# One load queue, sixteen early products and another share of the weight split in an eight-core post-LN block

## The chip, the cores and the metric

The kernel runs on the 8 cores of one Trainium2 chip, four cores to a die. Each core computes 512 of the 4096 tokens, without exchange between the cores. The metric is device microseconds of the slowest core, as the median of several executions. Traces come from single executions in which every core was recorded; unless another core is named, a row is of core 1, the slowest of the execution shown.

## The reference

```python
x = layernorm(x + attention(x, w_qkv, b_qkv, w_out, b_out))     # x: (4, 1024, 256), 16 heads of 16
x = layernorm(x + ffn(x))
# attention: softmax(q k^T / 4 + mask) v, then w_out. The mask allows a block of 128 tokens to see itself,
#   block 0 sees all, and all see block 0
# ffn: probs = softmax(x @ router_w + router_b); the 8 largest of 64 experts, weights scaled to sum 1
#   routed = sum over experts of weight * (silu(x @ w1[e] + b1[e]) @ w2[e] + b2[e])   # 256 -> 64 -> 256
#   shared = sum over 2 of silu(x @ sw1 + sb1) @ sw2 + sb2                            # 256 -> 512 -> 256
```

## The kernel before

A core gets all 1024 tokens of its batch row as keys, and 512 of them are its queries. All matrix products run in fp16 on pairs of halves: an fp32 tensor is scaled and rounded to a high half, and what the rounding lost is the low half. A product is then three matmuls (high by high, low by high, high by low). So each input has to be split before TensorE can use it: ScalarE makes the high half (`input_high`, L465), VectorE the low half (`input_low`, L626).

**Loads.** SyncE issues five input loads in a fixed order (L367): the first 128 rows of the query and key weights, of the tokens (`xk`, k = 0), then the same for k = 1, then the value and output weights (`wa`, load 4). After them it issues the first two groups of feed-forward weights, 1 MB each (`graw`, L369). ScalarE's own queue issues the two rows of biases (L481), once VectorE has zeroed the buffer, and the three small inputs (`router_w` L482, `b2` L483, `hidden_bias` L484), before ScalarE's first activation.

**Projections.** TensorE waits for the first high halves and multiplies (L898), k = 0 for six outputs (keys and queries of two halves of the heads), then k = 1, each ending with a bias product (L914). The bias halves come from GpSimd (`split_bias`, L411 to L415). ScalarE and VectorE take the six results out of PSUM (`qk_high` L471, `qk_low` L632); ScalarE does so after all eight `input_high` steps and after it has waited for the three small inputs (L487). Values of the keys are 16 pieces (`half_values`, seven matmuls each, L889). `VALUES_AFTER` is a list of how many maxima units go ahead of each piece.

**Attention.** Keys and queries are copied by DMA into stacks (`stack_keys` L345, `stack_queries` L361) that hold a quad of heads; the first stack comes from SyncE's and GpSimd's queues. For each of 4 quads TensorE makes 12 units of score products for the row maxima (`maxima`, L983 and L987), VectorE reduces them (L659), the maxima come back as two rows by DMA (L380, `mrl` the second), and the scores proper (L1030) wait for these rows. ScalarE takes the exponentials (L511), TensorE sums the values (L1056).

**Feed-forward.** 40 chunks of 128 hidden units. Their weights come in 10 groups of 1 MB, each in four pieces of 512 columns, that have to be split as well. GpSimd splits the first `POOL_GROUPS` = 6 groups (`split_group`: L439, L442, L447), and issues the loads of later groups between (L407). The pieces of the other groups are split by ScalarE (`weight_high`, L577) and VectorE (`weight_low`, L784) inside the chunk loop, one piece per chunk from chunk `SPLIT_CHUNK` = 9 on. In the first layernorm VectorE makes the shift of the even tiles with L741, from mean and reciprocal deviation, and ScalarE waits for it (L539).

The lines that set the order of the loads and of the first products:

```python
for n, (is_weight, k, cols) in enumerate(INPUT_LOADS):            # SyncE
    sp.dma_start(dst[:, k, cols], src[:, k, cols]).then_inc(s_in[n], 16)
...
for step in range(OUT_STEP + 1):                                  # ScalarE, after its five loads
    input_high(step)
act.wait_ge(s_small, 3 * 16)
...
pe.wait_ge(s_high, 2)                                             # TensorE's first wait
projection(0, 0, ((0, 0),), True)
```

Of the kernel before, what the change touches and what calls it, by code (L numbers as in the profile page):

```python
# [11 lines left out]
def post_ln_block_kernel(  # L12
# [28 lines left out]
    ALU = mybir.AluOpType  # L41
# [3 lines left out]
    _, KD, L = x_keys.shape  # L45
    _, NT, D = out.shape
    Q = NT * TB
    NB = L // TB
    _, _, E = router_w.shape
    _, NC = hidden_bias.shape  # L50
    NG, _, GW = w_ffn.shape
# [2 lines left out]
    NS = NC - NR  # L54
    TOPK = 8
    PE_GATES = 8
    POOL_GROUPS = 6
    EPS = 1e-5
    _, BW = bias_rows.shape
    B_OUT, B_ROUTER, B_SHARED = 3 * D, 4 * D, 4 * D + E  # L60
# [13 lines left out]
    MAXIMA = 12  # L74
    MAX_RATE = 11

    VALUES_AFTER = [0, 0, 0, 0, 2, 4, 6, 6, 6, 8, 10, 12, 14, 16, 18, 20]
    MAX_LEAD = 24
    ROWS_LAG = 2

# [71 lines left out]
    with ctx:  # L152
# [11 lines left out]
        braw = sb("braw", [128, BW])  # L164
        bpair = sb("bpair", [128, BW], f16)
        ones = sb("ones", [128, Q], f16)
        ones_out = sb("ones_out", [128, TB], f16)
        rwh, rwl = sb("rwh", [128, KD, E], f16), sb("rwl", [128, KD, E], f16)
        bcol = sb("bcol", [128, NC])
# [41 lines left out]
        rwraw = probs[0][:, 0, 0:KD * E].rearrange("p (k e) -> p k e", k=KD)  # L211
        b2raw = probs[0][:, 1, 0:D]
# [6 lines left out]
        bst, mv = sb("bst", [128, NT, 6]), sb("mv", [128, NT, 2])  # L219
        eps = sb("eps", [128, 2])  # L220
        std, rstd, nmr = sb("std", [128, NT]), sb("rstd", [128, NT]), sb("nmr", [128, NT])
# [4 lines left out]
        ps = ctx.enter_context(nc.psum_tensor("ps", [128, 8, 512], f32))  # L226
# [12 lines left out]
        s_bzero = sem("bias_rows_zeroed")  # L239
        s_blo = sem("bias_rows_loaded")  # L240
        s_in = [sem(f"inputs_loaded{n}") for n in range(5)]
        s_small = sem("small_inputs_loaded")
# [9 lines left out]
        s_late = [sem(f"last_ffn_weights_loaded{r}") for r in range(2)]  # L252
        s_whigh, s_wlow = sem("ffn_weight_pieces_high"), sem("ffn_weight_pieces_low")
        s_init = sem("vector_setup_steps")
# [19 lines left out]
        s_std, s_rstd, s_nm = sem("ln1_std"), sem("ln1_rstd"), sem("ln1_shift")  # L274
# [15 lines left out]
        s_n2 = [sem(f"ln2_done{h}") for h in range(2)]  # L290
        s_out = sem("output_stored")
        SETUP_DVE = 5

        evicted = [n + 1 for n in range(len(PROJECTIONS))]

# [14 lines left out]
                        (3, X_HALF[0]), (3, X_HALF[1]), (4, W_COLS[2]), (4, W_COLS[3])]  # L310
        VALUE_STEP, OUT_STEP = 6, 7

        SPLIT_CHUNK = 9
        LAST_PIECES = (NG - POOL_GROUPS) * NP

        def weight_piece(i):

            g, cols = POOL_GROUPS + i // NP, W_PIECES[i % NP]
            return g, graw[g % 2][:, cols], gh[:, g, cols], gl[:, g, cols]
# [43 lines left out]
        @block.sync  # L363
        def _(sp):
            for n, (is_weight, k, cols) in enumerate(INPUT_LOADS):
                dst, src = (wa, w_attn) if is_weight else (xk, x_keys)
                sp.dma_start(dst[:, k, cols], src[:, k, cols]).then_inc(s_in[n], 16)  # L367
            for g in range(2):
                sp.dma_start(graw[g][:, :], w_ffn[g, :, :]).then_inc(s_early[g], 16)  # L369
            stack_keys(sp, 0, s_stk[0])  # L370
            sp.wait_ge(s_qzero, 1)
            stack_queries(sp, 0, s_stk[0], (0,))
            stack_queries(sp, 1, s_stk[1])
            stack_keys(sp, 3, s_stk[3])
            stack_queries(sp, 3, s_stk[3])

            for q in range(NQ - 1):
                sp.wait_ge(s_free, ring_index("rows", q) + 1)
                for j, part in enumerate((mrh, mrl[:, :])):
                    sp.dma_start(qz[KROWS + j:KROWS + j + 1, q, :, :, :], part).then_inc(s_row[q], 16)  # L380


            sp.wait_ge(s_gt32, 1)
            sp.dma_start(gate_rows, gate_t).then_inc(s_grow, 16)
            sp.wait_ge(s_grow, 16)
            sp.wait_ge(s_st, NSTEPS)
            for n in range(PE_GATES // 4, NR // 4):
                if n - PE_GATES // 4 == 4:
                    for g in range(POOL_GROUPS + 2, NG):
                        sp.wait_ge(s_wlow, NP * (g - POOL_GROUPS - 1))  # L390
                        sp.dma_start(graw[g % 2][:, :], w_ffn[g, :, :]).then_inc(s_late[g % 2], 16)
                if n - PE_GATES // 4 >= 4:
                    sp.wait_ge(s_hc, 4 * (n - 4) + 4)
                for a in range(2):
                    rows = gate_rows[8 * n + a:8 * n + 8:2, :]
                    sp.dma_start(spread[n % 4][HALF * a:HALF * a + HALF, :, :],
                                 rows.unsqueeze(0).to_broadcast([HALF, 4, Q])).then_inc(s_spread[n % 4], 16)

            for t in range(NT):
                sp.wait_ge(s_n2[t // 2], t % 2 + 1)  # L400
                sp.dma_start(out[:, t, :], y[:, t, :]).then_inc(s_out, 16)
            sp.wait_ge(s_out, NT * 16)
# [58 lines left out]
        def _(act):  # L461
# [14 lines left out]
                               ps[:, VALUE_BANKS[n], :].rearrange("p (a d) -> p a d", d=HD), ACT.Copy,  # L476
                               scale=1.0 / (SX * SW)).then_inc(s_v, 1)

            act.wait_ge(s_bzero, 1)
            for j in range(2):  # L480
                act.dma_start(braw[64 * j:64 * j + 2, :], bias_rows).then_inc(s_blo, 16)  # L481
            act.dma_start(rwraw, router_w).then_inc(s_small, 16)  # L482
            act.dma_start(b2raw, b2).then_inc(s_small, 16)  # L483
            act.dma_start(bcol[:, :], hidden_bias).then_inc(s_small, 16)  # L484
            for step in range(OUT_STEP + 1):
                input_high(step)
            act.wait_ge(s_small, 3 * 16)  # L487
# [37 lines left out]

            act.wait_ge(s_init, SETUP_DVE)

# [5 lines left out]
            for h in range(2):  # L533
                if h:
                    y_high(0)
                t = 2 * h
# [32 lines left out]
            def weight_high(i):  # L569

                g, raw, high, _ = weight_piece(i)
                if i % NP == 0:
                    if g < POOL_GROUPS + 2:
                        act.wait_ge(s_raw[g % 2], 16 * (g // 2))
                    else:
                        act.wait_ge(s_late[g % 2], 16 * (g // 2 - POOL_GROUPS // 2))
                act.activation(high, raw, ACT.Copy, scale=SW).then_inc(s_whigh, 1)  # L577

            silu(0)
# [30 lines left out]
        def _(dve):  # L610
# [116 lines left out]
            for h in range(2):  # L727
                tiles = slice(2 * h, 2 * h + 2)
                for t in range(2 * h, 2 * h + 2):
                    dve.wait_ge(s_op, t + 1)  # L730
                    dve.bn_stats(bst[:, t, :], attended(t)).then_inc(s_bs, 1)
                for t in range(2 * h, 2 * h + 2):
                    dve.wait_ge(s_bs, t + 1)
                    dve.bn_aggr(mv[:, t, :], bst[:, t, :]).then_inc(s_ba, 1)
                if h == 0:
                    last_features_low(1)
                dve.wait_ge(s_std, h + 1)
                dve.reciprocal(rstd[:, tiles], std[:, tiles]).then_inc(s_rstd, 1)
                dve.wait_ge(s_rstd, h + 1)
                t = 2 * h  # L740
                dve.scalar_tensor_tensor(nmr[:, t:t + 1], mv[:, t, 0:1], -1.0, rstd[:, t:t + 1],  # L741
                                         ALU.mult, ALU.mult).then_inc(s_nm, 1)
                dve.tensor_scalar(y[:, t + 1, :], attended(t + 1), mv[:, t + 1, 0:1], rstd[:, t + 1:t + 2],
                                  ALU.subtract, ALU.mult).then_inc(s_y2, 1)
            for h in range(2):
# [132 lines left out]
        def _(pe):  # L878
# [37 lines left out]

            ALL = slice(0, Q)

            pe.wait_ge(s_high, 2)
            projection(0, 0, ((0, 0),), True)  # L920
            pe.wait_ge(s_high, 3)
# [416 lines left out]
```

## Time and profile before

| | |
|---|---|
| Median of the runs | 206.8 us (lowest 206.24) |
| Profiled execution | 207.8 us |
| Its span, by core | 199.2 to 206.0 us, core 1 the longest |
| Busy on core 1 | TensorE 179.3 us (87%), VectorE 126.2 (61%), ScalarE 107.0 (52%), GpSimd 74.7 (36%) |
| Share of the chain that ended last | TensorE 75%, DMA 11%, VectorE 7% |

The profiled execution took 1.8 us more than its longest span. A share of busy time is a mean over stages: TensorE is without a pause from about 97 us to the end, and waits a good deal before 48 us.

### The profile page before, as it was taken

Reading aid. Unit: us, or ns where it says so; the run is one execution under the profiler, and the core shown is the slowest. Engines: PE = TensorE matmul, PEld = TensorE weight load, DVE = VectorE, ACT = ScalarE, POOL = GpSimd, SP = SyncE. Lnnn points to the kernel's source line nnn. Section 1 sums busy time; section 2 is a strip of 40 time slices with the busy share of each in tenths; the row PEclk is TensorE's granted clock in tenths of the full one; section 3 lists DMA queues with packets and bytes.
Section 4 is the critical chain, followed back from the end, with each engine's and each line's share of the span. In section 5 each row is a group of like instructions: output and inputs, shape, how many; then the busy total and the mean of one; then the engine's idle time right before and its main releaser. Section 6 shows DMA issues by size and latency. Waiting matters only on the chain.

```text
span 206.0 us, 4268 instructions; the slowest of 8 cores (199.2 to 206.0 us)
## 1 busy us (share of the span) xinstructions
PE 179.3 (87%) x1740; PEld 120.8 (59%) x1740; DVE 126.2 (61%) x245; ACT 107.0 (52%) x169; POOL 74.7 (36%) x100
## 2 busy tenths in 40 slices
PE   0088639967999999979999999999999999999990
PEld 0034427534656577858666676666666666666680
DVE  6478916993868531264765256688778644444474
ACT  0363601123765866367966456666668544444442
POOL 8039799997999999910000000000000000000000
PEclk9999966996999999999999999999999999999998
DMA  5896278955041405050001699993844400000003
GB/s 100 108 399 253 65 163 131 103 180 224 13 169 43 180 29 199 11 200 6 0 3 25 153 210 213 212 235 40 283 89 117 90 0 0 0 3 0 0 3 102
DMA packets 8635, 22.43 MB, mean 109 GB/s; under 512 B 1460, under 2 KB 2996, under 8 KB 7336
## 3 DMA queue, kind: packets, MB, share of 16 engines
q1 hardware_dynamic: 6688, 14.79, 31.7%
q0 software_dynamic: 1200, 6.93, 9.8%
q10 hardware_dynamic: 728, 0.44, 0.8%
q8 instruction: 14, 0.23, 0.5%
q14 instruction: 5, 0.04, 0.1%
HBM read 19.11 MB, written 0.66 MB: 96 GB/s over the span
## 4 chain that ended last, share of the span: by engine, by line
PE 75%; DMA 11%; DVE 7%; ACTq 2%; SPq 1%; issue 1%; ACT 1%; DVEq 0%
PE ps L889 54%; DMA bcol<-hidden_bias 6%; PE ps L1030 5%; PE ps L1056 5%; PE ps L983 3%; DMA qz<-mrl 3%; DVE mx L659 3%; DMA qz<-xk 2%; PE ps L1043 2%; PE ps L987 1%; ACTq L482 1%; SPq L361 1%; PE ps L1004 1%; PE ps L1196 1%; DVE rwl L637 1%
## 5 line engine op out<-in xcount | busy, mean ns | idle before, releaser
L889 PE MATMUL ps<-gh,probs 128*128 128x256 f16 x320 | 54.4, 273 | 0.0
L889 PE MATMUL ps<-xh,gh 128*128 128x512 f16 (+1 forms) x172 | 47.8, 364 | 0.7 <-ACT xh L523 0.7
L554 ACT ACTIVATE wa<-ps,bcol 128x512 f32<-128x512 f32 x40 | 27.3, 686 | 34.5 <-PE ps L889 34.5
L889 PE MATMUL ps<-gl,probs 128*128 128x256 f16 x160 | 43.6, 273 | 0.0
L889 PEld LDWEIGHTS ps<-gh,probs 128*128 128x128 f16 x320 | 31.3, 98 | 11.3
L511 ACT ACTIVATE probs<-ps 128x1024 f32<-128x1024 f32 (+1 forms) x24 | 22.4, 953 | 15.1 <-PE ps L1030 11.6
L659 DVE TENSOR_REDUCE mx<-ps 128x2 f32<-128x512 f32 x32 | 20.4, 680 | 11.4 <-PE ps L983 11.4
L447 POOL TENSOR_TENSOR gl<-graw,gh 128x512 f16<-128x512 f32 x24 | 27.0, 1148 | 0.0
L889 PE MATMUL ps<-xh,gl 128*128 128x512 f16 (+1 forms) x86 | 24.3, 364 | 0.0
L889 PEld LDWEIGHTS ps<-xh,gh 128*128 128x128 f16 x172 | 16.6, 98 | 11.2 <-ACT xh L523 1.2
L775 DVE TENSOR_TENSOR probs<-xk,probs 128x512 f16<-128x512 f32 x32 | 21.9, 685 | 0.1
L565 ACT ACTIVATE probs<-xk 128x512 f16<-128x512 f32 x32 | 19.9, 623 | 2.8 <-DVE xk L770 2.8
L770 DVE TENSOR_TENSOR xk<-wa,qz 128x512 f32<-128x512 f32 x16 | 11.1, 691 | 14.4 <-ACT wa L554 14.4
L983 PE MATMUL ps<-ks,qz 128*128 128x256 f16 x64 | 12.8, 306 | 5.5 <-DMA qz<-xk 5.1
L889 PEld LDWEIGHTS ps<-gl,probs 128*128 128x128 f16 x160 | 15.7, 98 | 1.8
L1030 PE MATMUL ps<-qz,ks 128*128 128x64 f16 (+2 forms) x176 | 14.3, 225 | 2.6 <-DMA qz<-mrl 2.6
L898 PE MATMUL ps<-xh,wah 128*128 128x512 f16 (+2 forms) x20 | 5.6, 323 | 10.8 <-ACT xh L465 10.8
L439 POOL TENSOR_SCALAR graw<-graw 128x512 f32<-128x512 f32 x24 | 14.1, 615 | 1.4 <-DMA graw<-w_ffn 1.1
L442 POOL TENSOR_SCALAR gh<-graw 128x512 f16<-128x512 f32 x24 | 14.1, 609 | 0.0
L889 PEld LDWEIGHTS ps<-xh,gl 128*128 128x128 f16 x86 | 8.4, 98 | 8.9
L770 DVE TENSOR_TENSOR xk<-wa,ps 128x512 f32<-128x512 f32 x8 | 5.5, 687 | 11.9 <-PE ps L1196 11.9
L475 ACT ACTIVATE vs<-ps 128x512 f32<-128x512 f32 x4 | 2.4, 597 | 18.4 <-PE ps L889 18.4
(157 smaller groups left out, 270.1 us busy)
## 6 DMA issues: line engine op xcount, KB each, us to landing
graw<-w_ffn POOLq DMA_DIRECT2D x6, 1024.0 KB, 5.5
graw<-w_ffn SPq DMA_DIRECT2D x4, 1024.0 KB, 10.2
qz<-gate_rows SPq DMA_DIRECT2D x8, 512.0 KB, 7.0
ks<-gate_rows SPq DMA_DIRECT2D x4, 512.0 KB, 16.1
xk<-x_keys SPq DMA_DIRECT2D x2, 512.0 KB, 9.1
wa<-w_attn SPq DMA_DIRECT2D x2, 256.0 KB, 6.4
wa<-w_attn SPq DMA_DIRECT2D x1, 512.0 KB, 12.2
ks<-kh SPq DMA_DIRECT2D x2, 256.0 KB, 4.9
```

What stands on the lines that cost most here:

```text
L439: pool.tensor_scalar(src[:, cols], src[:, cols], SW, 1.0, ALU.mult, ALU.mult).then_inc(s_split, 1)
L442: pool.tensor_scalar(high[:, cols], src[:, cols], 1.0, 1.0, ALU.mult, ALU.mult).then_inc(s_split, 1)
L447: pool.tensor_tensor(low[:, cols], src[:, cols], high[:, cols], ALU.subtract).then_inc(s_split, 1)
L511: act.activation(probs[unit % 2][:, 2 * c:2 * c + 2, 0:w], ps[:, score_bank(n, 0):score_bank(n, 0) + 2, 0:w], ACT.Exp, scale=HD**-0.5 / SQ ...
L554: act.activation(hs[c % 4], ps[:, c % U_BANKS, :], ACT.Silu, bias=bcol[:, c:c + 1], scale=1.0 / (SX * SW)).then_inc(s_silu, 1)
L565: act.activation(hh[c % 4], hc[c % 4], ACT.Copy).then_inc(s_hh, 1)
L659: dve.reduce_max(dst, src, axis=AX.X).then_inc(s_free, 1)
L770: dve.tensor_tensor(hc[c % 4], hs[c % 4], gates, ALU.mult).then_inc(s_hc, 1)
L775: dve.tensor_tensor(hl[c % 4], hc[c % 4], hh[c % 4], ALU.subtract).then_inc(s_hl, 1)
L889: last = pe.matmul(dst, s, m, start=start and n == 0, stop=stop and n == len(terms) - 1, skip_group_check=skip)
L983: last = pe.matmul(ps[:, bank, 256 * (t % 2):256 * (t % 2) + 256], qz[:, q, c, e, TB * t:TB * t + TB], keys, start=True, stop=True)
L1030: last = pe.matmul(ps[:, score_bank(n, e), dst:dst + w], ks[:, q, c, TB * i:TB * i + TB], qz[:, q, c, e, src:src + w], start=q < NQ - 1 or ...
```

## The change

Four things change. The biases and the small inputs move from ScalarE's queue to SyncE's: the biases behind the first tokens, the small inputs behind the second tokens, ahead of the value and output weights. TensorE multiplies ones by ones 16 times (512 columns each, into a bank that nothing reads) ahead of its first wait for inputs. Two half-value pieces (4 and 5) move ahead of the first maxima and one (6) from after six units to after four. GpSimd splits five groups, ScalarE and VectorE five, starting one chunk earlier, with SyncE loading three late groups in place of two. The shift of layernorm 1 is written as a product with a per-partition scalar.

```diff
-    POOL_GROUPS = 6
+    POOL_GROUPS = 5
-    VALUES_AFTER = [0, 0, 0, 0, 2, 4, 6, 6, 6, 8, 10, 12, 14, 16, 18, 20]
+    VALUES_AFTER = [0, 0, 0, 0, 0, 0, 4, 6, 6, 8, 10, 12, 14, 16, 18, 20]
+        WARM_UPS = 16
-        SPLIT_CHUNK = 9
+        SPLIT_CHUNK = 8
...
                 sp.dma_start(dst[:, k, cols], src[:, k, cols]).then_inc(s_in[n], 16)
+                if n == 1:
+                    sp.wait_ge(s_bzero, 1)
+                    for j in range(2):
+                        sp.dma_start(braw[64 * j:64 * j + 2, :], bias_rows).then_inc(s_blo, 16)
+                if n == 3:
+                    sp.dma_start(rwraw, router_w).then_inc(s_small, 16)
+                    sp.dma_start(b2raw, b2).then_inc(s_small, 16)
+                    sp.dma_start(bcol[:, :], hidden_bias).then_inc(s_small, 16)
...
-            act.wait_ge(s_bzero, 1)
-            for j in range(2):
-                act.dma_start(braw[64 * j:64 * j + 2, :], bias_rows).then_inc(s_blo, 16)
-            act.dma_start(rwraw, router_w).then_inc(s_small, 16)
-            act.dma_start(b2raw, b2).then_inc(s_small, 16)
-            act.dma_start(bcol[:, :], hidden_bias).then_inc(s_small, 16)
...
-                        act.wait_ge(s_late[g % 2], 16 * (g // 2 - POOL_GROUPS // 2))
+                        act.wait_ge(s_late[g % 2], 16 * ((g - POOL_GROUPS) // 2))
...
-                dve.scalar_tensor_tensor(nmr[:, t:t + 1], mv[:, t, 0:1], -1.0, rstd[:, t:t + 1],
-                                         ALU.mult, ALU.mult).then_inc(s_nm, 1)
+                dve.tensor_scalar(nmr[:, t:t + 1], mv[:, t, 0:1], rstd[:, t:t + 1], -1.0,
+                                  ALU.mult, ALU.mult).then_inc(s_nm, 1)
...
+            pe.wait_ge(s_init, 1)
+            for _ in range(WARM_UPS):
+                pe.matmul(ps[:, 7, :], ones[:, 0:128], ones[:, :], start=True, stop=True)
             pe.wait_ge(s_high, 2)
```

## Rows read from the trace of the kernel before

**Rows 1.** Spans of the cores: us, and mean granted TensorE clock.
```profile
core 0: 201.4 us, clock 0.988
core 1: 206.0 us, clock 0.973
```

**Rows 2.** The chain that ended last: start us, us, what.
```profile
7.16 12.32 DMA bcol<-hidden_bias
...
33.33 1.76 PE ps L889 x21
...
41.48 6.26 DMA qz<-mrl
...
136.01 65.17 PE ps L889 x462
```

**Rows 3.** Timeline to 42 us: start, us, engine, line, out<-in [idle before].
```profile
8.35 1.28 ACT L465 ACT_TABLE_LOAD   x1 [8.35 <-issue]
...
10.85 1.13 PE L898 MATMUL ps<-xh,wah 128*128 128x512 f16 x2 [10.85 <-ACT xh L465]
10.91 1.29 DVE L626 SCALAR_TENSOR_TENSOR xl<-xk,xh 128x512 f16<-128x512 f32 x2
...
11.77 1.06 PE L898 MATMUL ps<-xh,wal 128*128 128x512 f16 x2
...
13.35 1.15 ACT L465 ACTIVATE xh<-xk 128x512 f16<-128x512 f32 x2 [1.47 <-DMA xk<-x_keys]
...
14.01 2.25 DVE L626 SCALAR_TENSOR_TENSOR xl<-xk,xh 128x512 f16<-128x512 f32 x2 [1.21 <-ACT xh L465]
...
14.52 0.38 PE L898 MATMUL ps<-xh,wal 128*128 128x512 f16 x1
...
14.73 0.38 PE L898 MATMUL ps<-xl,wah 128*128 128x512 f16 x1
...
15.80 1.95 POOL L415 TENSOR_TENSOR bpair<-braw,bpair 64x768 f16<-64x768 f32 x1
...
23.55 7.29 SPq L361 DMA_DIRECT2D qz<-xk  x9
...
27.46 2.36 POOL L439 TENSOR_SCALAR graw<-graw 128x512 f32<-128x512 f32 x4
...
29.19 1.01 PE L983 MATMUL ps<-ks,qz 128*128 128x256 f16 x4 [5.08 <-DMA qz<-xk]
...
41.32 0.62 POOL L407 DMA_DIRECT2D graw<-w_ffn  x1
```

**Rows 4.** ScalarE's queue from 10 to 12, then 12 to 14 us: packets, MB, share.
```profile
q10 hardware_dynamic: 11, 0.01, 4.1%
...
q10 hardware_dynamic: 193, 0.13, 19.8%
```

**Rows 5.** Busy time by stretch; its last three columns: granted clock, DMA share, GB/s.
```profile
18.00:20.00 2.00, 2.00 (x17) 1.06 (x16) 1.37 (x2) 0.50 (x2) 1.83 (x3) 1.00 0.34 137
```

**Rows 6.** Timeline of core 0 around its first row maxima.
```profile
26.09 1.01 PE L983 MATMUL ps<-ks,qz 128*128 128x256 f16 x4 [4.66 <-DMA qz<-xk]
...
37.75 0.59 SPq L380 DMA_DIRECT2D qz<-mrl  x1
...
39.95 0.62 POOL L407 DMA_DIRECT2D graw<-w_ffn  x1
...
41.87 0.60 PE L1030 MATMUL ps<-qz,ks 128*128 128x512 f16 x2 [0.44 <-DMA qz<-mrl]
```

**Rows 7.** Timeline in layernorm 1, line 741: core 2, then core 1.
```profile
82.67 2.69 DVE L741 SCALAR_TENSOR_TENSOR nmr<-mv,rstd 128x1 f32<-128x1 f32 x1
...
89.87 0.16 DVE L741 SCALAR_TENSOR_TENSOR nmr<-mv,rstd 128x1 f32<-128x1 f32 x1
```

**Rows 8.** Lines 447 and 577: count, ns minimum/median/maximum, first and last start.
```profile
L447 POOL TENSOR_TENSOR gl<-graw,gh x24: 1141/1147/1168, 32.1 to 86.7; 128x512 f16<-128x512 f32 x24
...
L577 ACT ACTIVATE gh<-graw x16: 612/617/623, 119.6 to 159.3; 128x512 f16<-128x512 f32 x16
```

## The prediction

> **What bounds the kernel now.** I read the spans of the cores first [rows 1]. The cores do the same work, yet core 1 needs 4.6 us more than core 0, and the metric is the slowest core. The chain that ended last comes next [rows 2]. From 136 us on it is one unbroken line of TensorE products; nothing that the change does for ScalarE, VectorE or GpSimd there can show unless it breaks that line. What the change can win lies in the front, where the chain leaves TensorE: it goes through the last of the small inputs, issued at 7.16 and waited for during 12.32 us, until 19.48, and through 6.26 us in which TensorE waits for the rows of maxima. The timeline shows how the front hangs together [rows 3]. ScalarE's first instruction starts at 8.35, when it has issued its five loads. TensorE's first product starts at 10.85. The second half of the tokens arrives at 13.35. The first stack's queries are ready for SyncE at 23.55, and the first maxima start at 29.19 after a wait of 5.08 us. Core 0 starts its maxima at 26.09 [rows 6]: 3.1 of the 4.6 us between the two cores are there already.
>
> **The change, part by part.** The sum is made on core 1 of the profiled execution (206.0 us span, 207.8 in all, 1.0 over the median of 206.8) and taken off the median.
>
> *One queue.* ScalarE loses its issues, so its table load and the first weight halves no longer start at 8.35, and the small inputs no longer bind at 19.48. What is late next is the second half of the tokens, on ScalarE, VectorE and TensorE alike. Its load is issued later than before, as SyncE now waits for VectorE's zeroing and issues the biases between; as it is among SyncE's first loads and still lands only at 13.35, it queues behind the first tokens, and I cost the later issue at nothing (bound: 0 to 2). From 13.35 on, ScalarE needs two token highs, two weight highs and three query and key highs at some 0.58 each, 1.15 for two [rows 3], and two short ones: it is done before 19. VectorE is later: from 14.01 two token lows at 1.29 to 2.25 (the same pair of operations in two places [rows 3]), two weight lows at 1.29, two small ones together about 0.65, three query and key lows at 1.94. That gives 19.2 to 20.1; I take 19.7 for the stack's queries in place of 23.55. TensorE is no bound: at one 512-column product per 0.21 us (the starts at 14.52 and 14.73 [rows 3]), six outputs of three products and a bias product for the second half take some 5 us, and three of them 2.6, from about 15.3. So this edit gives 3.8 us, provided that the way from the queries to the first maxima stays 5.6 us long [rows 3]. Below, it could give 1.0 (the small inputs gone, all else late by the same cause); above, 6 us, were the tokens to land as early as on core 0, whose first maxima are 3.1 earlier.
>
> The wait of SyncE for the zeroing holds the loads behind it, down to the 2 MB of feed-forward weights; ScalarE and TensorE wait for those loads. It lies under the arrival of the first tokens. GpSimd's bias split, now early, moves from beside the second tokens' lows to beside the first ones.
>
> On that, a row first: one and the same small operation of layernorm 1 takes 2.69 us on core 2, where GpSimd is in its subtraction, and 0.16 on core 1 [rows 7]. The Trainium skill's page "SBUF — State Buffer" (section "SBUF: two separate sides") says why: VectorE and GpSimd share a pair of ports as a lock that is held for a whole instruction, and a VectorE operation with two inputs from SBUF loses it to a GpSimd operation that reads SBUF. By that rule the first lows, which TensorE needs, can be held for the bias subtraction. Its price by the rows is one instruction of 1.95 us [rows 3], early, while TensorE still has until 13.35 before it runs dry; I count nothing, and keep 1.95 for the upper end.
>
> *Sixteen products of ones.* They can start once the ones are there, behind two memsets of VectorE, so near 3 us. The first products of before ran at the lower clock: 0.43 us a product at 11.77 (two in 0.85 to the next pair), against 0.21 from 14.5 on [rows 3]; these are 1.2 and 2.4 GHz. At the lower level all the way, 16 products last 6.8 us and end near 9.8, at worst 1 us after the first tokens are split; with a rise as late as before (some 2.6 us after the first product) they end near 8. They save half of 2.6 us of TensorE work, but TensorE waits for the second tokens anyway. Zero, with -1.3 to +1 as bounds.
>
> *Half values.* Before, five pieces lie among the first six units of maxima, three of them as 21 products in 1.76 us [rows 2], 0.59 each. Two move into TensorE's wait for the stack, 1.2 us; I take 1.0, as VectorE's reductions are close behind. Bounds 0 and 1.5.
>
> *The rows of maxima.* On core 1 the second row is issued at 41.48 [rows 2], 0.2 after GpSimd has issued a load of 1 MB at 41.32 [rows 3], and lands 6.26 us later; TensorE stands idle for 2.6 us of that. On core 0 the row goes out 2.2 us ahead of that load and TensorE waits 0.44 us [rows 6]. GpSimd's load follows its first split at 27.46 [rows 3] by a fixed amount of work, and the first split follows the stacks, so the 3.8 us move both; the half values move the row alone by 1.0. The row would go 0.8 us ahead. Between the two cores by proportion this saves some 1.0 us of the 2.6; bounds 0 and 2.6.
>
> *Five groups.* GpSimd's last subtraction starts at 86.7 and six groups are 24 of them [rows 8]; a group is four at 1.15, and eight scalings of 0.59, four in 2.36 [rows 3], 9.3 us. It ends before layernorm 1 in place of inside it. The lock of 2.69 us on core 2 goes, by this and by the new form of the operation, but core 1 had 0.16: nothing on the slowest core. ScalarE and VectorE get four pieces more at 0.62 each [rows 8], under the unbroken products of rows 2; if that cover were gone, 2.5 us. SyncE's third late load waits for 12 pieces, five chunks ahead of its first use.
>
> Sum: 3.8 + 1.0 + 1.0 = 5.8 us, 206.8 to 201.0.
>
> **The rivals.** *The order of the loads doesn't matter.* ScalarE's queue might have been served fairly beside SyncE's, and its transfers late because all were. Then the small inputs land at 19.5 in any queue, and only the half values and the row are left: 206.8 - 2.0 = 204.8. Against it: that queue had issued all by 8.35, yet 11 packets of it moved from 10 to 12 us and 193 in the next two [rows 4], so it stood behind the other. The Trainium skill's page "DMA: Bandwidth & Descriptors" (section "Issuing engines are not separate DMA queues") has the fair version as its rule: loads of all issuing engines interleave on the same 16 DMA engines, and a second issuer saves only issue time. These rows don't agree with it for the first 10 us.
>
> *The stack waits behind the feed-forward weights.* Both are in SyncE's queue. The 2 MB were nearly through at 18 to 20 us [rows 5], and the stack came at 23.55. Now it comes at 19.7, and the keys' parts sooner. If the weights end at 20.5, as the loads ahead of them have grown, the stack's transfers start an average of 1.5 us late, and GpSimd, which issues its own, does not: the row loses its 0.8 us of lead. 206.8 - (3.8 - 1.5) - 1.0 = 203.5. For it: nothing makes the 4.3 MB fewer. Against: core 1 loses only what lies past 19.7.
>
> *Slower: the small inputs hold up the last weights.* ScalarE takes all eight input highs before the first query and key high, so load 4 (value and output weights) is in the way, and it now stands behind three loads of short pieces. Before, its highs were out of the way when ScalarE waited for the small inputs until 19.48. Its two highs cost 1.15 us, so the edit loses from the point at which load 4 lands after 18.3. If the small ones' 12.32 us [rows 2] are their own and not their queue's, load 4 lands near 21: 2.7 us late, the row collides, and only 1.0 of the half values comes back: 208.5.
>
> *Better.* The tokens land as on core 0 on every core, no row meets a load: 6 + 1 + 2.6, 197.2.
>
> **How the numbers follow.** The forecast 201.0 has 60% (198 to 203), the order without effect 12%, the stack behind the weights 13%, the slower case 5%, the better one 10%. At most 2 in 10 may lie outside: the range goes from 196.5, just under the better case, to 206.0, which takes in the rivals at 203.5 and 204.8 and leaves them a part of the 1.95 us of the lock; only the slower case lies out. A measurement of this kernel tells some 2% from no change, 4.1 us, so faster means under 202.7: nine tenths of the forecast, all of the better case and a third of the stack's, 0.68. Slower, over 210.9, is the slower case at its worst: 0.03. The same: 0.29.
>
> **What would show it.** In the profile after: ScalarE's table load starts before 8 us; no wait of ScalarE for the small inputs; products of 0.21 us from the first token product on; the first query issue of SyncE near 19.7 and the first maxima near 25.3 on the slowest core; the second row of quad 0 issued ahead of GpSimd's load, with a wait under 2 us; GpSimd done by 75; the products unbroken from about 92 us to the end and as long as before. I am wrong if the wait for the stack grows by what the splits gain, if load 4 ends ScalarE's wait after 18 us, or if the slowest core stays 4 us behind the others for a reason outside the loads.

## The result, and the profile after

The changed kernel took 204.93 us in the median against 206.56 before; the ratio is 0.9914, with a 95% interval from 0.9886 to 0.9941. The gain is clear of noise, 1.8 us where 5.8 were forecast, but under the 2% that the prediction asks of a faster kernel (202.7 us). Two kernels below (e4 and e9) had a single execution in which no die ran at a lower granted clock; they have a time, but no ratio.

The profiled execution took 205.58 us, 0.65 above the median. Its longest core is another one than before, and the cores lie 7.8 us apart where they lay 6.8 apart. First the spans of three cores.

```profile
core 1: 196.0 us, clock 0.990
...
core 6: 203.8 us, clock 0.973
core 7: 198.8 us, clock 0.987
```

The chain of core 6 (start, us, what) no longer holds the small inputs of [rows 2]. In their place stands load 4. Two waits of the attention's front remain, for the second stack and for the row, with VectorE's reductions of the maxima (`mx`) between them.

```profile
5.50 9.87 DMA wa<-w_attn
...
26.05 4.27 DMA qz<-xk
...
30.80 2.48 DVE mx L662 x4
...
36.93 8.05 DMA qz<-mrl
```

The timeline of core 6, which answers to [rows 3]:

```profile
0.74 1.28 ACT L474 ACT_TABLE_LOAD   x1 [0.74 <-PEq L1330]
...
2.87 6.38 PE L924 MATMUL ps<-ones 128*128 128x512 f16 x16 [2.87 <-DVE ones L615]
9.08 0.59 PE L901 MATMUL ps<-xh,wah 128*128 128x512 f16 x2
9.51 0.59 PE L901 MATMUL ps<-xh,wal 128*128 128x512 f16 x2
...
10.50 2.12 DVE L629 SCALAR_TENSOR_TENSOR wal<-wa,wah 128x512 f16<-128x512 f32 x1
...
15.40 1.15 ACT L474 ACTIVATE wah<-wa 128x512 f16<-128x512 f32 x2 [4.40 <-DMA wa<-w_attn]
...
19.98 6.88 SPq L362 DMA_DIRECT2D qz<-xk  x9
...
24.02 2.36 POOL L448 TENSOR_SCALAR graw<-graw 128x512 f32<-128x512 f32 x4
...
24.21 0.81 PE L989 MATMUL ps<-ks,qz 128*128 128x256 f16 x6 [2.53 <-DMA qz<-xk]
...
30.37 0.61 PE L989 MATMUL ps<-ks,qz 128*128 128x256 f16 x4 [1.26 <-DMA qz<-xk]
...
36.93 2.02 SPq L389 DMA_DIRECT2D qz<-mrl  x1
37.87 0.62 POOL L416 DMA_DIRECT2D graw<-w_ffn  x1
...
45.03 1.04 PE L1036 MATMUL ps<-qz,ks 128*128 128x512 f16 x2 [4.41 <-DMA qz<-mrl]
```

Read it from the top. The table load starts at 0.74, and the queries go out at 19.98. The first maxima start at 24.21, 5.0 us ahead of core 1 before. The second row of maxima goes out at 36.93, 4.6 us earlier than before. Up to there the slowest core has gained what the forecast's 3.8 + 1.0 say. But the scores start at 45.03, only 2.75 us ahead of core 1 before (47.78), and the span is 2.2 us shorter. The loss is in the last three rows: the row is issued 0.94 us ahead of GpSimd's load, as forecast, and still takes 8.05 us. TensorE waits 4.41 us, and its next stretch (second row below: the stretch, PE's busy time, and as the third number from the end the granted clock) runs at 0.50, the lower of its two levels.

```profile
40.00:44.00 4.00, 0.38 (x4) 0.11 (x2) 1.74 (x4) 0.00 (x0) 3.58 (x4) 0.83 0.75 261
44.00:48.00 4.00, 2.97 (x11) 1.46 (x12) 0.88 (x2) 1.64 (x2) 3.13 (x6) 0.50 0.55 182
```

Cores 1 and 5 answer to [rows 6]. On core 1 the row leads by 2.03 us and TensorE's first scores wait for nothing; on core 5 it goes out 0.03 behind the load.

```profile
35.13 0.57 SPq L389 DMA_DIRECT2D qz<-mrl  x1
37.16 0.62 POOL L416 DMA_DIRECT2D graw<-w_ffn  x1
...
38.89 0.61 PE L1036 MATMUL ps<-qz,ks 128*128 128x512 f16 x2
```

```profile
38.78 0.62 POOL L416 DMA_DIRECT2D graw<-w_ffn  x1
38.81 1.43 SPq L389 DMA_DIRECT2D qz<-mrl  x1
...
44.80 0.60 PE L1036 MATMUL ps<-qz,ks 128*128 128x512 f16 x2 [2.30 <-DMA qz<-mrl]
```

Core 7, with 1.38 us of lead, has no wait there either. Those two cores have the spans 196.0 and 198.8; the other six wait 1.41 to 4.41 us. Before, one core of eight waited over 0.5 us for the first rows (core 1, 2.62).

The start of the first scores decides a core's span: from there to its end each of the eight cores needs 157.1 to 159.0 us, while the starts lie between 38.89 (core 1) and 45.56 (core 2). Before, it was 158.2 to 161.2, the most on core 2, whose TensorE waited 2.56 us in layernorm 1.

GpSimd ends earlier than in [rows 8], and layernorm 1's operation of [rows 7] is short:

```profile
L456 POOL TENSOR_TENSOR gl<-graw,gh x20: 1141/1148/1167, 28.7 to 73.1; 128x512 f16<-128x512 f32 x20
```

```profile
87.55 0.21 DVE L744 TENSOR_SCALAR nmr<-mv,rstd 128x1 f32<-128x1 f32 x1
```

### The profile page after: what moved, and what is told of

Read it like the earlier page. It is cut to its first block, busy times and chain, and to the rows that moved or that the text cites. A ratio compares the mean times of both kernels' runs of the same rounds, so it can differ in the third digit from the quotient of the medians.

```text
span 203.8 us, 4296 instructions; the slowest of 8 cores (196.0 to 203.8 us)
## 1 busy us (share of the span) xinstructions
PE 184.1 (90%) x1756; PEld 122.3 (60%) x1756; DVE 128.1 (63%) x249; ACT 108.9 (53%) x173; POOL 66.2 (32%) x87
## 4 chain that ended last, share of the span: by engine, by line
PE 73%; DMA 11%; DVE 8%; SPq 4%; ACT 2%; issue 1%; DVEq 0%
PE ps L892 52%; PE ps L1036 6%; PE ps L1062 5%; DMA wa<-w_attn 5%; DMA qz<-mrl 4%; DVE mx L662 3%; PE ps L989 2%; SPq L362 2%; DMA qz<-xk 2%; PE ps L1049 2%; DVE kl L635 1%; PE ps L993 1%; PE ps L1010 1%; PE ps L1202 1%; DVE wal L629 1%
## 5 line engine op out<-in xcount | busy, mean ns | idle before, releaser
L892 PE MATMUL ps<-xh,gl 128*128 128x512 f16 (+1 forms) x86 | 24.3, 364 | 0.0
L456 POOL TENSOR_TENSOR gl<-graw,gh 128x512 f16<-128x512 f32 x20 | 22.5, 1148 | 0.0
L568 ACT ACTIVATE probs<-xk 128x512 f16<-128x512 f32 x32 | 19.9, 623 | 2.8 <-DVE xk L773 2.8
L1036 PE MATMUL ps<-qz,ks 128*128 128x64 f16 (+2 forms) x176 | 14.8, 229 | 4.4 <-DMA qz<-mrl 4.4
L989 PE MATMUL ps<-ks,qz 128*128 128x256 f16 x64 | 12.1, 292 | 4.6 <-DMA qz<-xk 3.8
L787 DVE SCALAR_TENSOR_TENSOR gl<-graw,gh 128x512 f16<-128x512 f32 x20 | 13.7, 685 | 0.0
L1036 PEld LDWEIGHTS ps<-qz,ks 128*128 128x128 f16 x176 | 9.2, 101 | 6.3 <-DMA qz<-mrl 4.7
L580 ACT ACTIVATE gh<-graw 128x512 f16<-128x512 f32 x20 | 12.3, 617 | 0.0
L448 POOL TENSOR_SCALAR graw<-graw 128x512 f32<-128x512 f32 x20 | 11.8, 614 | 1.2 <-DMA graw<-w_ffn 1.0
```

The source lines that it names most:

```text
L456: pool.tensor_tensor(low[:, cols], src[:, cols], high[:, cols], ALU.subtract).then_inc(s_split, 1)
L568: act.activation(hh[c % 4], hc[c % 4], ACT.Copy).then_inc(s_hh, 1)
L787: dve.scalar_tensor_tensor(low, raw, SW, high, ALU.mult, ALU.subtract).then_inc(s_wlow, 1)
L892: last = pe.matmul(dst, s, m, start=start and n == 0, stop=stop and n == len(terms) - 1, skip_group_check=skip)
L989: last = pe.matmul(ps[:, bank, 256 * (t % 2):256 * (t % 2) + 256], qz[:, q, c, e, TB * t:TB * t + TB], keys, start=True, stop=True)
L1036: last = pe.matmul(ps[:, score_bank(n, e), dst:dst + w], ks[:, q, c, TB * i:TB * i + TB], qz[:, q, c, e, src:src + w], start=q < NQ - 1 or ...
```

## The experiments

The change is five edits, with the new form of layernorm 1's shift as the fifth, and the runs take them apart. Ratios are to the kernel before on the same chip, with their 95% intervals. The theory: the front gains what was forecast, and a part is given back where a row of maxima meets GpSimd's load, a part where the second half of quad 0's maxima waits for the second stack (30.37 above). The rivals: another edit takes the gain back, or the queue gives none.

### The load held for the rows

**e1**, the changed kernel with one wait more:

```diff
                     if g == 1 and n == 0:
+                        pool.wait_ge(s_row[0], 2 * 16)
                         load_group(2)
```

> The changed kernel, with GpSimd's 1 MB load of weight group 2 held until the first two rows of maxima have landed. Theory A (the front gains 3 to 5 us up to the first maxima, and a part is given back where the rows of maxima meet this load: TensorE waits 1.4 to 4.4 us there on six of eight cores): the wait falls under 0.7 us on all cores, the load goes out 2 to 5 us later with nobody waiting for it, and the time falls from 204.9 to about 202.5 (201.5 to 203.5). Rival B (the rows are late for another reason, ScalarE's queries or the keys still in transfer): the wait stays over 1.4 us and the time stays at 204.9 or goes up. Rival C (the other edits cost what the front gains): the wait goes, the time stays within 0.5 us of 204.9.

202.12 us, 0.9784 (0.9728 to 0.9841). No core waits over 0.44 us for the first rows. On core 6:

```profile
39.31 1.18 SPq L389 DMA_DIRECT2D qz<-mrl  x1
41.95 0.62 POOL L416 DMA_DIRECT2D graw<-w_ffn  x1 [3.13 <-DMA qz<-mrl]
...
42.93 0.60 PE L1037 MATMUL ps<-qz,ks 128*128 128x512 f16 x2
```

On core 6 the load goes out 4 us later than after the change alone, and on no core does TensorE wait for GpSimd or for the load. From the first scores to the end every core needs 157.1 to 157.5 us. 0.9784 against 0.9914 is 2.7 us (1.4 to 4.0 by the two intervals): the collision's price, shown by taking it away.

**e2**, the same line in the kernel before.

> The kernel before with the same hold alone. Theory A: only cores like core 1, whose row met the load, gain; typical cores waited 0.2 to 0.4 us and have nothing to win. 206.6 falls by 0.5 to 2 us, to about 205.3. Rival B: no change, 206.6. If it falls as much as the changed kernel does by the same hold, the collision is no work of the change.

211.13 us, 1.0210 (1.0146 to 1.0274): slower, which neither theory had. The rows no longer wait, but TensorE now waits 2.17 to 4.75 us in layernorm 1 on every core. Core 0 there, VectorE and then GpSimd:

```profile
84.40 4.87 DVE L742 SCALAR_TENSOR_TENSOR nmr<-mv,rstd 128x1 f32<-128x1 f32 x1
```

```profile
84.77 4.47 POOL L448 TENSOR_TENSOR gl<-graw,gh 128x512 f16<-128x512 f32 x4
```

The held load pushed the last group's subtractions of GpSimd into layernorm 1, and a VectorE operation of 0.16 us took 4.87, until the fourth subtraction was done. So the hold alone doesn't pay; it needs an edit that keeps the two apart.

**e7**, e2 with the changed kernel's form of that operation:

```diff
-                dve.scalar_tensor_tensor(nmr[:, t:t + 1], mv[:, t, 0:1], -1.0, rstd[:, t:t + 1],
-                                         ALU.mult, ALU.mult).then_inc(s_nm, 1)
+                dve.tensor_scalar(nmr[:, t:t + 1], mv[:, t, 0:1], rstd[:, t:t + 1], -1.0,
+                                  ALU.mult, ALU.mult).then_inc(s_nm, 1)
```

> The kernel before with the load of weight group 2 held for the rows (which put GpSimd's last subtractions into layernorm 1 and cost 2 to 4.7 us there on every core), and with the changed kernel's form of the layernorm operation. If the form frees the operation from GpSimd's lock, the wait of TensorE at layernorm 1 falls from 2.2 to 4.7 us to about 0.7, and the time from 211 to about 207. If the lock takes both forms, or catches other operations of VectorE there, 210 to 211.

204.11 us, 0.9871 (0.9828 to 0.9913), 7 us less than e2. That is more than the longest wait: on core 0 of e2 TensorE's granted clock reads 0.50 from 88 to 96 us, behind the wait, and 1.00 in e7. These two small edits alone give as much as the whole change (0.9914) or more. Core 0, VectorE and GpSimd:

```profile
85.23 0.21 DVE L742 TENSOR_SCALAR nmr<-mv,rstd 128x1 f32<-128x1 f32 x1
```

```profile
82.79 4.50 POOL L448 TENSOR_TENSOR gl<-graw,gh 128x512 f16<-128x512 f32 x4
```

GpSimd subtracts as before and the operation runs beside it in 0.21. The Trainium skill's page "SBUF — State Buffer" (section "SBUF: two separate sides") makes the lock depend on VectorE's reading two inputs from SBUF against a GpSimd operation that reads it too; the trace agrees, with 4.87 us for the form with two tensors of SBUF against 0.21 for the one with a tensor and a per-partition scalar.

### Single edits on the kernel before

**e3**, the one queue alone (the queue hunks of the change).

> The kernel before with the small inputs and biases moved to SyncE's queue, and nothing else of the change. Theory A: the queries are ready 2 us earlier on typical cores and 4 us on core 1, the first maxima too; the half values stay where they were, so the row of maxima keeps its old distance to GpSimd's load or loses some of it. Time 204.5 to 206.0. Rival C (the queue gives the predicted 3.8 us, and other edits take it back): 202.8. Rival D (the order of the loads gives nothing): 206.6.

205.88 us, 0.9946 (0.9896 to 0.9996). SyncE issues the first queries at 19.4 to 20.4 on the eight cores, against 19.9 to 23.6 before. The first maxima start 1.7 us earlier in the middle of the cores (24.3 against 26.0), and seven cores wait 0.96 to 1.97 us for some row: rival C's 202.8 did not come.

**e4**, the changed kernel without the queue hunks.

> The changed kernel with the small inputs and biases back on ScalarE's queue: the products of ones, the half values, the five groups and the new form of the layernorm operation alone. Theory A: the start is as late as before (first maxima at 25 to 29 us), the half values give up to 1 us: 205.6 to 206.8. Rival C: these edits cost, 207 to 209. Rival D: all of the gain is here, 204.9.

202.05 us in its single execution, under every number of the expectation. The trace is of another execution, in which core 0 spans 198.7 us. It says how the other edits do well by themselves:

```profile
37.79 0.59 SPq L381 DMA_DIRECT2D qz<-mrl  x1
40.17 0.62 POOL L408 DMA_DIRECT2D graw<-w_ffn  x1
...
41.51 0.60 PE L1034 MATMUL ps<-qz,ks 128*128 128x512 f16 x2
```

The row leads by 2.4 us and nothing waits; no core waits over 0.45 us for the first rows. In the middle of the cores the one queue brings the load forward by some 2 us and the row by 0.8.

**e5**, the half values alone (the hunk of `VALUES_AFTER`).

> The kernel before with the later half values alone: two more pieces run while TensorE waits for the first stack. The changed kernel on the old queue came to 202.05 us in its one undisturbed execution, so most of its gain stands without the queue. Theory A2 (what the old order loses is TensorE's time between the first maxima and the rows, which sets the row's lead over GpSimd's load): the second row goes out 1 to 2 us earlier against the load, no row meets it, 206.6 falls to 204.0 to 205.5. Rival (the gain of that kernel was its five groups): 206.6.

206.28 us, 1.0005 (0.9962 to 1.0049). Nothing; four cores still wait 0.82 to 2.39 us for the first rows.

**e6**, five groups alone (`POOL_GROUPS`, `SPLIT_CHUNK` and the count on `s_late`).

> The kernel before with five of the ten weight groups split by GpSimd in place of six, alone. Theory of the prediction (nothing on the slowest core): 206.6. Rival (layernorm 1 on cores 2, 3 and 5 loses 0.9 to 2.6 us to GpSimd's last subtractions, and in other executions such a core is the slowest): 204.5 to 206.0, and no wait over 0.8 us of TensorE at layernorm 1 on any core.

207.01 us, 1.0008 (0.9964 to 1.0051). No core waits 0.9 us in layernorm 1 any more, and six cores span 198.9 to 200.4. The two others, at 205.0 and 205.3, wait 3.60 and 2.87 us for the row, and they set the time. On core 2 the lock's 2.56 us are gone, and the time stays. So the edits need not add up: the time is that of the slowest of eight cores, and three hazards (the late stack, the row that meets the load, the lock) fall on different cores. Taking one away uncovers the next.

The lead alone doesn't say what a row pays: on cores 0 and 2 of this run it is 0.31 and 0.22 us, and they don't wait.

**e9**, e1 without the queue hunks.

> The changed kernel with the load of weight group 2 held for the first rows, and the small inputs and biases back on ScalarE's queue: against the run with the hold alone (ratio 0.978 to before) it prices the one queue without any row meeting a load. The prediction's term: 3.8 us more than there, 206. Theory A3 (the queue moves the typical core by about 1.8 us, but the slowest of the eight waits for the second stack either way): within 1 us of it, 201.5 to 203.

202.14 us in its single execution, as e1. One execution prices nothing to a microsecond, but 206 is out: with the stacks issued as they are, the queue has no 3.8 us for the slowest core.

### The second stack

In e1 cores 3 and 6 still wait 3.24 and 3.46 us for the second stack, at about 30 and 32 us.

**e8**, e1 with half of the second stack's query issues on ScalarE's queue:

```diff
-            stack_queries(sp, 1, s_stk[1])
+            stack_queries(sp, 1, s_stk[1], (0,))
...
+            stack_queries(act, 1, s_stk[1], (1,))
             values(0)
             stack_queries(act, 2, s_stk[2])
```

> The changed kernel with the load of weight group 2 held for the first rows, and half of the second stack's six query issues moved from SyncE's queue to ScalarE's. Theory A: SyncE's issues bind the second stack (nine take 6.9 us), so it lands up to 2.3 us earlier, the wait of 3.2 to 3.5 us before the second half of the maxima on the slowest cores falls under 1.5, and the time falls from 202.1 to about 200.5. Rival (the transfers themselves bind, 9.8 us from the first issue): the wait stays, 202.1; and ScalarE's half values, now behind three more issues, could make it 203.

203.54 us, 0.9816 (0.9744 to 0.9889): no gain. The second stack did come earlier (core 0: the second half of the maxima, at 29.34, waits for no DMA), but the third, quad 1's, is now issued later (23.53 on core 0, 20.95 in e1) and binds:

```profile
23.53 6.18 ACTq L362 DMA_DIRECT2D qz<-xk  x6
...
29.34 1.03 PE L991 MATMUL ps<-ks,qz 128*128 128x256 f16 x4
...
34.21 0.61 PE L991 MATMUL ps<-ks,qz 128*128 128x256 f16 x4 [1.41 <-DMA qz<-xk]
```

**e12**, e1 with quad 1's stack issued later, to leave the DMA engines to the second one:

```diff
+            act.wait_ge(s_stk[0], 6 * 16)
             stack_queries(act, 2, s_stk[2])
...
+                if g == 0:
+                    stack_keys(pool, 2, s_key[2])
...
```

(the keys go out behind GpSimd's first scalings in place of ahead of them).

> The changed kernel with the same hold, and the stacks of quad 1 later: ScalarE issues its queries when the first stack has landed, GpSimd its keys after its first four scalings. Theory A3 (the transfers of quad 1 run beside the second stack of quad 0 and delay it): the wait for the second stack falls under 1.5 us on every core and the time to 200.5 to 201.5. Rivals: the second stack is bound by its own pieces, no change, 202.1; or quad 1's maxima now wait for their stack, 203 to 204.

207.37 us. Ten of its twelve executions took 207.2 to 208.1 us, and the ratio of 0.9876 (0.9795 to 0.9958) rests on the other two, of 203.9 and 204.2: it is no better than e1, and mostly worse. Seven cores still wait 0.70 to 3.07 us for the second stack, and quad 1's binds on five, as on core 7:

```profile
37.48 1.03 PE L992 MATMUL ps<-ks,qz 128*128 128x256 f16 x4 [5.20 <-DMA qz<-xk]
```

So quad 1's transfers weren't what held the second stack, or not by much.

**e14**, e7 (old order of the loads) with the stacks divided anew: what is needed early goes first in both queues, and ScalarE's share is what is needed last.

```diff
-            stack_queries(sp, 1, s_stk[1])
+            stack_queries(sp, 1, s_stk[1], (0,))
+            stack_queries(sp, 2, s_stk[2])
             stack_keys(sp, 3, s_stk[3])
-            stack_queries(sp, 3, s_stk[3])
...
+            stack_queries(act, 1, s_stk[1], (1,))
             values(0)
-            stack_queries(act, 2, s_stk[2])
+            stack_queries(act, 3, s_stk[3])
```

> The kernel before with the hold and the form, loads in the old order, and another division of the stacks' issues: ScalarE issues half of the second stack's queries and then those of quads 2 and 3; SyncE the other half, then quad 1's, then the keys of quads 2 and 3. Theory A3 (SyncE's nine issues delay the second stack): the waits for the second stack (3.2 us on one core, 0.3 to 0.4 on three) go, the slowest core gains up to 2 us: 202.5 to 204, ratio 0.980 to 0.987. Rival (transfers bind, or quad 1's stack now comes late): 204 to 206.

203.36 us, 0.9868 (0.9817 to 0.9918), the ratio of e7. No wait for the second stack is left, but with the first maxima at 24.4 to 27.6 the first stack sets the pace, and nothing is won.

**e16**, e1 with the same division.

> The changed kernel with the hold of the load and the rearranged issue of the stacks. Theory A3: every core starts its scores near 39 us as the best cores of the run with the hold alone do (38.8 to 39.2), spans of 196 to 198, time 199 to 200.5, ratio 0.967. Rival (quad 1's stack or the transfers give it back): 202, no better than the hold alone (0.978).

199.99 us, 0.9701 (0.9651 to 0.9752): the fastest kernel here with e18, under e14 clearly and under e1 with intervals that just meet. The spans lie within 1.4 us:

```profile
core 5: 196.8 us, clock 0.994
...
core 7: 195.4 us, clock 0.997
```

On core 0, SyncE's and ScalarE's issues and the second half of the maxima, which waits for no DMA:

```profile
19.40 8.91 SPq L362 DMA_DIRECT2D qz<-xk  x12
20.01 2.01 ACTq L362 DMA_DIRECT2D qz<-xk  x3
...
28.71 0.60 PE L991 MATMUL ps<-ks,qz 128*128 128x256 f16 x4
```

Two waits are left behind the first maxima, 0.21 us on core 7 and 1.33 on core 5. What bound the second stack was mostly the row of nine issues on SyncE, 6.9 us long: in core 6's chain after the change the ninth starts at 26.05, 6.07 us after the first, and lands 4.27 later. (The division changes the queue along with the issue, and no run tells the two apart.) The Trainium skill's page "DMA: Bandwidth & Descriptors" (section "Issuing engines are not separate DMA queues") says that a second issuer saves only the issue time, usually small beside the DMA; here the issues took 6.07 us and the landing of the last 4.27.

### What the single edits are worth without collisions

**e13**, e7 with the one queue; **e15**, e14 with the one queue.

> The kernel before with the hold of the load and the changed kernel's layernorm form (ratio 0.987, 204.1 us), and with the one queue, nothing else of the change: the queue's price where no row meets a load and no lock catches layernorm 1. The prediction's term: 3.8 us less, 200.3, ratio 0.969. Theory A3 (the typical core gains 1.8 us, the slowest waits for the second stack): 0 to 2 us less, 202 to 204, ratio 0.977 to 0.987. Rival (the queue is worth nothing): 0.987.

> The same as the run above with the one queue: the pair prices the queue where the second stack doesn't bind. Theory A3 (the second stack hides the queue's gain): 2 to 3 us less than the run above, 200 to 201.5, and more than the queue gains without the rearranged stacks. Rival (the queue is worth what it shows): the same difference as without it.

e13: 202.50 us, 0.9834 (0.9778 to 0.9890), 0.8 us under e7, with overlapping intervals. e15: 201.92 us, 0.9803 (0.9757 to 0.9850), 1.3 us under e14, the intervals overlapping a little. Alone the queue is worth about a microsecond here and in e3 (1.1), not 3.8, and none of the three prices stands well clear of the noise. The second stack hides little of it: theory A3 falls in its size. In e15 four cores still wait 2.56 to 3.66 us for quad 1's stack, where one core of e16 waits 1.33. e16 has the other edits of the change as well, and the next pair says which of them counts.

**e17**, e16 without the sixteen products of ones; **e18**, e16 with the old places of the half values.

> The best version so far (hold, rearranged stacks, 0.970) without the sixteen products of ones. Prediction: 0 (-1.3 to +1), 0.964 to 0.975. Rival W (the products of ones let the keys of the second tokens be ready about 1 us earlier, at 16.9 in place of 17.6 to 18.6, and the stacks behind them land earlier): first maxima 1 us later, a wait of 2 to 3 us for quad 1's stack on some cores, 201.5 to 202.5, ratio 0.977 to 0.981.

> The best version so far with the old places of the half values. Prediction: 1.0 us slower, 0.975. Rival W: no change, 0.970, since VectorE's reductions set the pace between the first maxima and the row. If both this and the run without the products of ones stay at 0.970, the 2 us are the five groups'.

e17: 202.16 us, 0.9844 (0.9807 to 0.9881), 3.0 us slower than e16. e18: 199.61 us, 0.9712 (0.9677 to 0.9746), no difference. In e16 the half values are worth nothing, and the products of ones, put at nothing, about 3 us. The second tokens' products complete six outputs, and a bias product (L919) ends each. Core 0 of e16, then core 6 of e17, where the first of these outputs ends and the second begins:

```profile
14.13 0.38 PE L919 MATMUL ps<-ones,bpair 128*128 128x512 f16 x1
14.82 0.39 PE L903 MATMUL ps<-xh,wah 128*128 128x512 f16 x1 [0.32 <-DVE xl L631]
```

```profile
12.31 0.63 PE L903 MATMUL ps<-xh,wah 128*128 128x512 f16 x1
12.74 0.63 PE L903 MATMUL ps<-xh,wal 128*128 128x512 f16 x1
...
16.32 0.38 PE L919 MATMUL ps<-ones,bpair 128*128 128x512 f16 x1
16.53 0.38 PE L903 MATMUL ps<-xh,wah 128*128 128x512 f16 x1
```

With the ones, TensorE has done the first output and waits 0.32 us for a low of the second tokens. Without them the first tokens' products start 0.43 us apart (12.31, 12.74), and the second output begins at 16.53 with no wait ahead of it: TensorE itself binds. These two cores lie 1.7 us apart. In the middle of the cores the second tokens' products begin 1.4 us later without the ones (14.9 against 13.5) and the first maxima 1.3 (25.3 against 24.0). Five cores of e17 then wait 0.64 to 2.40 us for quad 1's stack, where one of e16 does.

**e10** and **e11** take the same two out of e1.

> The changed kernel with the same hold and without the sixteen products of ones. The prediction's term is 0, with -1.3 to +1 as bounds: 201 to 203.3, ratio about 0.978. Rival (the products of ones, which let the first token products and the ones behind them run at 0.21 us, are worth more because the first stack's queries are bound by TensorE as well): 203.5 to 204.5.

> The changed kernel with the same hold and the old places of the half values. The prediction's term: 1.0 us slower, 203. Theory A3 (where the second half of the maxima waits for the second stack, the pieces between lie under that wait): no change, 202.1, on the slowest cores; at most 0.5 us.

e10: 202.87 us, 0.9809 (0.9732 to 0.9887). e11: 201.64 us, 0.9749 (0.9686 to 0.9812). Neither differs from e1 by more than the intervals. That the second stack covers the ones' gain there is likely but not shown: without them the first maxima of e10 still start 1.0 us later in the middle of the cores (25.4 against 24.4).

## Why the prediction was wrong

The direction held, the size didn't: the time lies inside the range, at its upper part.

- **What bounds the kernel.** Right: the front decided, and the line of products behind it stayed as it was. Most signs came: the table load at 0.74, products 0.21 us apart from the first token product on, the queries near 19.7, GpSimd done by 75. The wait under 2 us for the row did not.
- **One queue: 3.8 us, ways to 19.7 and 25.3.** The places came on the slowest core (19.98 and 24.21 on core 6), and the queries' place by the queue alone (e3). The price was too high: it was read from core 1, the latest of the eight, and in the middle of the cores the first maxima gained 1.7 us in e3. By itself the edit is worth about 1 us (e3, e13, e15). "TensorE is no bound" failed too: in e17 it comes to the second tokens without a wait, and in e16, with faster products ahead of them, 1.4 us earlier.
- **The bias split beside the first lows: counted at nothing.** The lock did come there. On core 6 a weight low took 2.12 us (10.50 above) beside GpSimd's subtraction (10.12 to 12.07), against 0.69 before, and TensorE then waits 0.31 us for the next low. On this core that is small, as counted.
- **Sixteen products of ones: 0.** The reason was wrong: in the kernel before, TensorE waits for the second tokens on no core. It starts their products at 13.7 to 16.3 us without a pause, and behind the first three of them core 1 waits for GpSimd's bias halves:

```profile
17.81 0.39 PE L914 MATMUL ps<-ones,bpair 128*128 128x512 f16 x1 [0.74 <-POOL bpair L415]
```

With the ones it does wait for a low of the second tokens, 0.31 to 0.46 us in e16. The size is about 3 us in e16 against e17, outside the bounds of -1.3 to +1; in e1 against e10 it is 0.5, inside them and inside the noise. No run takes the ones out of the changed kernel as it stands.
- **Half values: 1.0.** Mis-sized: nothing in e5, e11 and e18. In core 6's chain VectorE's reductions fill the time between the second stack (30.37) and the row (36.93), so TensorE's pieces there cost nothing.
- **The rows of maxima: 1.0 won.** This is the step that failed. The lead of 0.8 us was met on core 6 (0.94) by luck, as the eight cores have leads from -1.80 to 2.03. Its price was not met: I went between two cores "by proportion", which gives some 1.6 us of wait at that lead, and the trace has 4.41. The price isn't in proportion to the lead at all: in this execution the six cores under 1 us pay 1.41 to 4.41, the least of them core 2, whose row is 1.80 behind the load, and the two above pay nothing. Before, one core met the load; after, six do, as the load follows the stacks by a fixed amount of work and the rows are held by the second stack besides. In place of 1.0 won, the wait of the slowest core grew by 1.8 (4.41 for 2.62): 2.8 us off, and e1 wins 2.7 back. That is most of the 4.0 us between forecast and result.
- **Five groups: 0.** Right for the time by itself (e6), for a reason that the next kernel can't count on: the lock that they avoid makes TensorE wait 2 to 5 us as soon as GpSimd ends later (e2), and the new form alone avoids it as well (e7).
- **One core's sum.** The terms were summed on core 1. With each hazard on another core, taking away what holds core 1 leaves core 2 at a span of 202.8 us, so even a right sum for core 1 would not have been the kernel's.
- **The rivals.** Order without effect has the time almost exactly (204.8), by luck: the slowest core's front came 5 us earlier (1.5 in the middle of the cores), and the row gave much of it back. The stack behind the weights (203.5) shows on core 2 at most, where the first maxima start 7.9 us after the first query issue, against 3.8 to 5.6 on the others. Load 4 did become what ScalarE waits for (15.37), well under the 18.3 from which it was to cost; it stands in core 6's chain all the same.

What stays open: how much the queue gives the slowest core once the ones are there (e4 and e9, on one execution each, rule out 3.8 us and no more), why a row that meets the load pays 4 us on one core and nothing on another, and why quad 1's stack comes late in e15 on four cores and not on the others.

## What to carry to other kernels

A small transfer that an engine waits for and a large load issued within about a microsecond of it are a hazard, not a price to interpolate: order them with a wait. Before work is put at nothing because its engine "waits anyway", look for that wait in the rows, and look again with the other edits in place. With the slowest of eight cores as the metric, list each core's hazards; a gain on the slowest is capped by the next one.

## What the runs showed of the hardware

- The row beside a 1 MB load took 8.05 us from issue to landing on core 6; ahead of the held load, in e1, it released GpSimd 2.6 us after its issue (39.31 to 41.95).
- In e2 VectorE's operation waited through four subtractions of GpSimd in a row, 4.87 us: it did not get in between two of them.
- The lower speed of the first products doesn't show in the granted clock: in e17 the starts lie 0.43 us apart at 12 to 14 us, which fits 1.2 GHz by the 0.21 of the later ones, while the column (third from the end) reads 1.00.

```profile
12.00:14.00 2.00, 2.00 (x6) 0.75 (x5) 2.00 (x3) 0.00 (x0) 1.83 (x3) 1.00 0.92 251
```
